# Third attention of a four-layer network: PSUM banks divided four to three instead of three to four, one pair of small transfers issued by another engine

## The chip, the cores and the metric

One NeuronCore of a Trainium2 chip runs the whole program in one launch. The metric is device time of that launch in microseconds, the median of several runs. The engines are PE (matrix product, writes PSUM), DVE (vector), ACT (activation functions, reads PSUM), POOL and SP (here it only issues transfers). Each engine runs its own instruction list in order and waits on semaphores. PSUM has eight banks; a bank of 128 partitions holds 512 float32 values of each.

## The reference, cut to what matters

The network has four layers of attention and a feed-forward part. The change lies in the third attention, run here with 8 sequences of 512 tokens, 16 heads of 8 values each, causal, with a learnt term for the distance between query and key:

```python
scores = jnp.einsum('bhqd,bhkd->bhqk', Q, K) / SCALE
scores = scores + jnp.einsum('bhqd,qkd->bhqk', Q, rel_k) / SCALE
scores = jnp.where(causal[None, None], scores, -jnp.inf)
attn = jax.nn.softmax(scores, axis=-1)
out = jnp.einsum('bhqk,bhkd->bhqd', attn, V)
out = out + jnp.einsum('bhqk,qkd->bhqd', attn, rel_v)
```

rel_k and rel_v are rows of a table, picked by the distance, which is held at 128 at most.

## The kernel before

`relative_heads` works through 64 pairs of heads (8 sequences of 8 pairs). `par` is the head of a pair, and each pair takes four steps `t`, one for each block of 128 tokens, so that there are 256 steps. Two pairs are a quad, which is what is attended to at once. All engines walk through the same steps, each with its own list; work for a pair is spread over many steps, and the lead is fixed by the code.

- Twenty-one steps ahead of a pair (`MAKE`), `relative` (L1078) makes its two relative products, one bank each. ACT copies both to SBUF (L1225), SP stores them to HBM (L1032) and four steps later reads them back askew into `BIAS` (L1039, four transfers).
- Nine steps ahead (`LEAD_R`), `scores` (L1089) makes the first scores of a step's block, one bank for each head, only for their row maxima. DVE adds BIAS to them and takes the maximum (L1192 for the far part, L1197 for the window and the result, which it reads out with a second instruction of the same line).
- Four steps ahead (`MINUS`) PE turns the pair's maxima (L1167) into one bank, ACT copies them to `MT` (L1241), and two transfers of 2 KB (L1045, SP) put them below the queries in `QS`, so that the next product subtracts them.
- In a step itself, `turned_scores` (L1098) puts BIAS, transposed, into a bank for each head (L1108, L1111) and adds the scores with keys as rows (L1117). With block 0 of a pair it first waits for the maxima to have landed (L1114). ACT takes the exponential (L1235).
- Nine to fourteen steps later PE makes the output (L1134 in two halves, L1143, L1151) in the bank `o_ps`, with DVE (L1213) in between; ACT copies it (L1247) and SP stores it (L1057).

Seven of the eight banks go to scores. `st_ps` has three, used in turn by the turned scores: number e = 2t + par waits until number e − 3 has been read by ACT. `s_ps` has four, used in turn by relative products ("r"), first scores ("s") and turned maxima ("m"), numbered through in the order in which PE makes them; `slot` (L1071) waits until the one four numbers back has been read, by ACT for r and m, by DVE for s. A pair takes eleven numbers in this order, with the step that they belong to:

```
t = 3 (mod 4): r0 r1 s s | t = 0: s s m | t = 1: s s | t = 2: s s
```

`relative` and `scores` ask for both of their banks before the first product. On PE, in each step, `relative` (if any) comes ahead of `scores`, that ahead of `turned_scores`, that ahead of the maxima and of the output.

On SP everything is in one list: with t = 0 (mod 4) the store of one pair (L1032), the four BIAS transfers of another (L1039) and the two of the maxima (L1045); with each sequence but the last two, one step later, four loads of the queries and keys two sequences on (L1022, 384 KB each); with each quad four output stores.

Of the kernel before, what the change touches and what calls it, by code (L numbers as in the profile page):

```python
# [11 lines left out]
ALU = mybir.AluOpType  # L12
ACT = mybir.ActivationFunctionType
AX = mybir.AxisListType

P = 128
B, S, D = 8, 512, 128
NT = B * S // P
TB = S // P
# [922 lines left out]
def relative_heads(nc, stage, ident, ident_bf, qd3, kd3, out_d, vall, skew_d, rel_k, tiles, spare):  # L942
# [5 lines left out]
    with Scope(nc, stage) as s:  # L948
# [5 lines left out]
        MT = s.sb("MT", [4, 2, S], BF16)  # L954
        VB = spare[:, 0:2 * S].rearrange("p (a f) -> p a f", a=2)
        RS = spare[:, 4 * S:8 * S].rearrange("p (a h c) -> p a h c", a=2, c=P)
        st_ps, s_ps, o_ps = s.ps("st_ps", [P, 3, S]), s.ps("s_ps", [P, 4, S]), s.ps("o_ps", [P, S])
        loaded = [s.sem("loaded0"), s.sem("loaded1")]
        scores_ready, max_ready, hilo = s.sem("scores_ready"), s.sem("max_ready"), s.sem("hilo")
        mt_ready, mt_copied = s.sem("mt_ready"), s.sem("mt_copied")  # L960
# [54 lines left out]
        @block.sync  # L1015
        def _(sp):
            def load(b):
                for t, d in ((QS, qd3), (KS, kd3)):
                    for par in range(2):
                        dst = t[64 * par:64 * par + KR6, b % 2, :]  # L1020
                        of = d[b].rearrange("r (g a t) -> r g a t", a=2, t=S)[:, :, par, :]
                        sp.dma_start(dst.rearrange("r (g t) -> r g t", t=S), of).then_inc(loaded[b % 2], 16)  # L1022

            sp.sem_inc(loaded[0], 16 * 4)
            load(1)
            for t in range(MAKE, END_R):
                k = pair_of(t, MAKE + 1)
                if k is not None:
                    sp.wait_ge(rel_copied, 2 * k + 2)
                    if k >= SLOTS_D:  # L1030
                        sp.wait_ge(bias_loaded[(k - SLOTS_D) % SLOTS_R], 16 * len(BIAS_WINDOWS) * ((k - SLOTS_D) // SLOTS_R + 1))
                    sp.dma_start(middle(k % SLOTS_D), RS[:, k % 2]).then_inc(rel_stored[k % SLOTS_D], 16)  # L1032
                k = pair_of(t, MAKE + 5)
                if k is not None:
                    sp.wait_ge(rel_stored[k % SLOTS_D], 16 * (k // SLOTS_D + 1))
                    if k >= SLOTS_R:
                        sp.wait_ge(st_ready, 2 * TB * (k - SLOTS_R + 1))
                    for r0, n, c0, m in BIAS_WINDOWS:
                        sp.dma_start(BIAS[r0:r0 + n, k % SLOTS_R, :, c0:c0 + m], window(k % SLOTS_D, r0, n, c0, m)  # L1039
                                     ).then_inc(bias_loaded[k % SLOTS_R], 16)  # L1040
                k = pair_of(t, MINUS)
                if k is not None:
                    sp.wait_ge(mt_copied, k + 1)
                    for par in range(2):
                        sp.dma_start(cols(QS, KR6 + MROWS, (k // 8) % 2, par, k % 8, 0, S)[KR6:KR6 + MROWS], MT[2 * par:2 * par + 2, k % 2, :]  # L1045
                                     ).then_inc(mt_loaded[k % 2], 16)
                b = batch_of(t, 33)
                if b is not None and b + 2 < B:
                    sp.wait_ge(st_ready, 64 * (b + 1))
                    load(b + 2)  # L1050
                T = quad_of(t, ATTEND_AT + TB)
                if T is not None:
                    b, u = T // 4, T % 4
                    sp.wait_ge(o_copied, T + 1)
                    for h in range(4):
                        to = bass.AP(out_d.tensor, out_d.offset + (b * H + 4 * u + h) * (HD + 1) * S, [[S, HD + 1], [1, S]])
                        sp.dma_start(to, OS[32 * h:32 * h + HD + 1, T % 2, :]).then_inc(o_stored[T % 2], 16)  # L1057
            for c in range(2):
                sp.wait_ge(o_stored[c], 16 * 4 * (NQ // 2))
# [10 lines left out]
        def _(pe):  # L1070
            def slot(kind, k):  # L1071

                r = ring[kind, k]
                if r >= 4:
                    pe.wait_ge(*freed(*users[r - 4]))
                return s_ps[:, r % 4, :]

            def relative(k):  # L1078
                b, g = k // 8, k % 8
# [18 lines left out]
            def turned_scores(t):  # L1098
                k, kb = t // TB, t % TB
                b, g = k // 8, k % 8  # L1100
                if kb == 0:
                    pe.wait_ge(bias_loaded[k % SLOTS_R], 16 * len(BIAS_WINDOWS) * (k // SLOTS_R + 1))
                q0 = kb * P
                for par in range(2):
                    e = 2 * t + par
                    if e >= 3:
                        pe.wait_ge(probs_ready, e - 2)
                    pe.matmul(st_ps[:, e % 3, q0:q0 + P], BIAS[:, k % SLOTS_R, TB * par + kb, P:2 * P], ident[:],  # L1108
                              start=True, stop=False, is_transpose=True, skip_group_check=True)
                    if kb + 1 < TB:  # L1110
                        pe.matmul(st_ps[:, e % 3, q0 + P:q0 + 2 * P], BIAS[:, k % SLOTS_R, TB * par + kb + 1, 0:P], ident[:],  # L1111
                                  start=False, stop=False, is_transpose=True, skip_group_check=True)
                if kb == 0:
                    pe.wait_ge(mt_loaded[k % 2], 16 * 2 * (k // 2 + 1))  # L1114
                for par in range(2):
                    e = 2 * t + par
                    pe.matmul(st_ps[:, e % 3, q0:S], cols(KS, KR6 + MROWS, b % 2, par, g, q0, P), cols(QS, KR6 + MROWS, b % 2, par, g, q0, S - q0),  # L1117
                              start=False, stop=True, skip_group_check=True).then_inc(st_ready, 1)

            def band(T, half):  # L1120
# [60 lines left out]
        def _(dve):  # L1181
            for t in range(MAKE, END_R):
                a = t + LEAD_R
                if 0 <= a < STEPS_R:
                    k, j = a // TB, a % TB
                    w, ww = (j + 1) * P, min((j + 1) * P, 2 * P)
                    if j == 0:
                        dve.wait_ge(bias_loaded[k % SLOTS_R], 16 * len(BIAS_WINDOWS) * (k // SLOTS_R + 1))
                    if w > ww:
                        for par in range(2):  # L1190
                            dve.wait_ge(scores_ready, 2 * a + par + 1)
                            dve.tensor_reduce(FAR[:, 2 * (j % 2) + par:2 * (j % 2) + par + 1], s_ps[:, ring["s", 2 * a + par] % 4, 0:w - ww], AX.X, ALU.max)  # L1192
                        dve.drain()
                    for par in range(2):
                        dve.wait_ge(scores_ready, 2 * a + par + 1)
                        win = s_ps[:, ring["s", 2 * a + par] % 4, w - ww:w]
                        dve.tensor_tensor_reduce(win, win, BIAS[:, k % SLOTS_R, TB * par + j, 2 * P - ww:2 * P], 1.0,  # L1197
                                                 FAR[:, 2 * (j % 2) + par:2 * (j % 2) + par + 1] if w > ww else -3.0e38,
                                                 ALU.add, ALU.max, NM[:, k % 2, j, par:par + 1]).then_inc(max_ready, 1)
                    if j == TB - 1:  # L1200
                        if k >= 2:
                            dve.wait_ge(mt_ready, k - 1)
                        dve.drain()
                        dve.tensor_copy(NMB[:, k % 2, :, :, 0], NM[:, k % 2])
                        dve.drain()
                        dve.tensor_tensor(NMB[:, k % 2, :, :, 1], NM[:, k % 2], NMB[:, k % 2, :, :, 0], ALU.subtract).then_inc(hilo, 1)
# [10 lines left out]
        def _(act):  # L1217
            for t in range(MAKE, END_R):
                k = pair_of(t, MAKE)
                if k is not None:  # L1220
                    if k >= 2:
                        act.wait_ge(rel_stored[(k - 2) % SLOTS_D], 16 * ((k - 2) // SLOTS_D + 1))
                    for par in range(2):
                        act.wait_ge(rel_ready, 2 * k + par + 1)
                        act.activation(RS[:, k % 2, TB * par:TB * par + TB].rearrange("p h c -> p (h c)"), s_ps[:, ring["r", 2 * k + par] % 4, :], ACT.Copy  # L1225
                                       ).then_inc(rel_copied, 1)
                if 0 <= t < STEPS_R:
                    k, kb = t // TB, t % TB
# [3 lines left out]
                    for par in range(2):  # L1232
                        e = 2 * t + par
                        act.wait_ge(st_ready, e + 1)
                        act.activation(probs(T, 2 * p + par, kb, kb * P, S - kb * P), st_ps[:, e % 3, kb * P:S], ACT.Exp).then_inc(probs_ready, 1)  # L1235
                k = pair_of(t, MINUS)
                if k is not None:
                    act.wait_ge(mt_ready, k + 1)
                    if k >= 2:
                        act.wait_ge(mt_loaded[k % 2], 16 * 2 * (k // 2))  # L1240
                    act.activation(MT[:, k % 2, :], s_ps[0:4, ring["m", k] % 4, :], ACT.Copy).then_inc(mt_copied, 1)  # L1241
                T = quad_of(t, ATTEND_AT + TB - 1)
                if T is not None:
                    act.wait_ge(pv_done, T + 1)
# [1696 lines left out]
```

## Time and profile before

| | |
|---|---|
| median of 3 runs | 3612.91 us (3604.38 to 3622.46) |
| profiled execution | 3603.58 us, of which the span is 3601.8 us |
| busy share of the span | PE 73%, DVE 61%, ACT 44%, POOL 24% |
| the third attention's steps | from 2222 to about 2775 us of the span |
| queue of SP's transfers there | 67.8% of the 16 DMA engines' time, 82.16 MB |

In a timeline each row is a run of equal instructions on one engine: where it starts, how long it lasts from the first start to the last end, and in brackets how long the engine had been idle ahead of it and who released it. PE is matrix products, PEld the loading of their weights, which runs beside them.

### The profile page before, as it was taken

The numbers are of one execution on the slowest core, as the hardware profiler recorded it, in microseconds if no ns is written. First come the engines' busy times: TensorE is split into PE (matmuls) and PEld (weight loads), VectorE is DVE, ScalarE is ACT, GpSimd is POOL, SyncE is SP. The second block draws the span as 40 slices with busy tenths as digits, with TensorE's granted clock in tenths as the row PEclk, the third lists the DMA queues.
The fourth block names the chain that finished last, engine by engine and source line by source line (L and its number), as shares of the span: only waits on it lengthen the run. The fifth ranks groups of instructions, "written<-read, shape, count | busy, mean of one in ns | idle before, by whom it ended". The sixth has DMA issues, their size and how long they took to land. (4 is left out here: it accounts for less than half of the span.)

```text
span 3601.8 us, 71139 instructions
## 1 busy us (share of the span) xinstructions
PE 2629.6 (73%) x26219; PEld 1488.6 (41%) x26283; DVE 2198.8 (61%) x4593; ACT 1586.3 (44%) x3977; POOL 859.6 (24%) x1125
## 2 busy tenths in 40 slices
PE   4788867577666777787777764888888419688886
PEld 2344435455443444444444432554454309622221
DVE  6676659454875566666666544665564513488885
ACT  3456632321223455554545523554554012176765
POOL 4100012222224444444444321000000060132220
PEclk8799978687887989999999976999999559888989
DMA  6322130000100000000000038777673362424331
GB/s 187 65 57 57 40 129 16 1 1 6 47 1 21 11 22 11 17 16 11 21 11 21 11 84 219 156 166 167 149 161 81 96 187 73 70 44 65 64 59 29
DMA packets 332596, 238.90 MB, mean 66 GB/s; under 512 B 58770, under 2 KB 307420, under 8 KB 332132
## 3 DMA queue, kind: packets, MB, share of 16 engines
q1 hardware_dynamic: 306884, 204.08, 25.2%
q0 software_dynamic: 9184, 21.03, 2.0%
q10 hardware_dynamic: 16192, 9.30, 0.9%
q8 instruction: 212, 3.47, 0.4%
q14 instruction: 124, 1.02, 0.1%
HBM read 117.38 MB, written 101.21 MB: 61 GB/s over the span
## 5 line engine op out<-in xcount | busy, mean ns | idle before, releaser
L860 DVE TENSOR_REDUCE a_soft_NM<-a_soft_s_ps 128x2 f32<-128x1024 f32 (+3 forms) x512 | 512.5, 1019 | 166.2 <-PE a_soft_s_ps L786 95.9
L906 ACT ACTIVATE a_soft_PTS<-a_soft_st_ps 128x512 f32<-128x512 f32 (+3 forms) x1024 | 458.2, 523 | 144.6 <-PE a_soft_st_ps L762 97.7
L757 PE MATMUL a_soft_st_ps<-a_soft_QS,a_soft_KS 50*128 50x512 bf16 (+4 forms) x1024 | 258.9, 366 | 46.1 <-ACT a_soft_PTS L906 25.3
L1235 ACT ACTIVATE a_soft_PTS<-a_soft_st_ps 128x512 f32<-128x512 f32 (+3 forms) x512 | 196.2, 438 | 206.2 <-PE a_soft_st_ps L1117 206.1
L799 PE MATMUL a_soft_o_ps<-a_soft_PTS,a_soft_VR 128*32 128x512 f32 (+3 forms) x2048 | 248.7, 560 | 0.1
L2520 POOL TENSOR_TENSOR f_run_QK<-f_run_QK,w_RAW 128x512 f32<-128x512 f32 x128 | 163.3, 1275 | 351.5 <-DVE w_RAW L2575 349.2
L2389 PE MATMUL f_run_ps<-f_WQKV,f_run_HT 128*128 128x512 f32 x384 | 229.3, 688 | 18.8 <-POOL f_run_HT L2513 10.6
L2713 ACT ACTIVATE f_run_PB<-f_run_ps,f_run_MX 128x128 f32<-128x128 f32 x512 | 179.8, 377 | 135.2 <-DVE f_run_MX L2597 135.2
L2366 PE MATMUL f_run_ps<-net_ident,f_run_PB 128*128 128x128 f32 x512 | 86.4, 325 | 154.5 <-DVE f_run_PB L2585 154.5
L2597 DVE TENSOR_REDUCE f_run_MX<-f_run_ps 128x8 f32<-128x1024 f32 x64 | 78.4, 1225 | 189.5 <-PE f_run_ps L2356 189.5
L757 PEld LDWEIGHTS a_soft_st_ps<-a_soft_QS,a_soft_KS 54*128 54x128 bf16 (+1 forms) x1024 | 71.8, 95 | 257.1 <-ACT a_soft_PTS L906 164.9
L2528 POOL TENSOR_TENSOR f_run_QK<-f_run_QK,f_run_RN 128x512 f32<-128x512 f32 x128 | 168.9, 1319 | 31.6 <-issue 17.9
L781 PE MATMUL a_soft_s_ps<-a_soft_QS,a_soft_KS 48*128 48x512 bf16 x512 | 124.4, 417 | 51.2 <-DVE a_soft_NM L860 28.5
L1192 DVE TENSOR_REDUCE a_soft_FAR<-a_soft_s_ps 128x1 f32<-128x128 f32 (+1 forms) x256 | 79.7, 353 | 117.0 <-PE a_soft_s_ps L1095 116.8
L2366 PEld LDWEIGHTS f_run_ps<-net_ident,f_run_PB 128*128 128x128 f32 x512 | 69.1, 163 | 198.2 <-issue 198.2
L2570 DVE TENSOR_TENSOR f_run_QK<-f_run_ps,f_TAB 128x512 f32<-128x512 f32 x128 | 88.2, 689 | 96.9 <-PE f_run_ps L2395 61.2
L1066 POOL COPY a_VR<-net_XN 128x128 f32<-128x128 f32 x32 | 9.4, 294 | 565.9 <-PE a_soft_o_ps L1151 559.2
L1197 DVE CUSTOM_DVE_ANT_0 a_soft_s_ps<-a_soft_s_ps,a_BIAS 128x128 f32<-128x128 f32 (+1 forms) x256 | 86.8, 382 | 91.6 <-PE a_soft_s_ps L1095 60.4
L781 PE MATMUL a_soft_s_ps<-a_soft_KS,a_soft_QS 52*128 52x128 bf16 (+3 forms) x512 | 106.1, 321 | 48.2 <-DMA a_soft_KS<-a_alibi_bf 36.4
L1108 PE MATMUL a_soft_st_ps<-net_ident,a_BIAS 128*128 128x128 f32 x512 | 138.2, 309 | 0.1
L2671 ACT ACTIVATE f_run_SQ<-f_run_ps 128x512 f32<-128x512 f32 x128 | 78.3, 611 | 117.0 <-PE f_run_ps L2389 112.4
L1197 DVE CUSTOM_DVE_ANT_0 a_soft_s_ps<-a_soft_s_ps,a_BIAS,a_soft_FAR 128x256 f32<-128x256 f32 x256 | 115.2, 491 | 14.7
(421 smaller groups left out, 6326.9 us busy)
## 6 DMA issues: line engine op xcount, KB each, us to landing
a_BIAS<-skew_d SPq DMA_DIRECT2D x256, 159.0 KB, 4.4
skew_d<-net_XNT SPq DMA_DIRECT2D x64, 512.0 KB, 3.6
query_rows_d<-a_proj_PARTS SPq DMA_DIRECT2D x96, 128.0 KB, 3.3
key_rows_d<-a_proj_PARTS SPq DMA_DIRECT2D x96, 128.0 KB, 3.6
a_soft_QS<-query_rows_d SPq DMA_DIRECT2D x32, 384.0 KB, 8.2
f_run_V<-f_run_V SPq DMA_DIRECT2D x16, 512.0 KB, 4.5
heads_d<-a_soft_OS SPq DMA_DIRECT2D x384, 18.0 KB
query_rows_d<-a_proj_PARTS POOLq DMA_DIRECT2D x48, 128.0 KB, 3.3
```

The lines of the kernel that those rows point to most:

```text
L757: last = pe.matmul(st_ps[:, e % 3, q0:S], cols(KS, KX, buf, par, g, kb * P, P), cols(QS, KX, buf, par, g, q0, S - q0), start=True, stop=fu ...
L781: last = pe.matmul(out[:, 0:w], cols(x, KA, b % 2, par, g, j * P, P), cols(y, KA, b % 2, par, g, 0, w), start=True, stop=full, skip_group_ ...
L799: last = pe.matmul(o_ps[32 * h:32 * h + 32, q0:S], VR[:, T % 2, h, kb, :], PTS[:, T % 2, h, kb, q0:S], start=(kb == 0), stop=(kb == TB - 1 ...
L860: dve.tensor_reduce(NM[:, T % 2, j, p, :], s_ps[:, ring["s", a] % 2, :, 0:width(j)], AX.X, ALU.max, negate=True).then_inc(max_ready, 1)
L906: act.activation(PTS[:, T % 2, 2 * p + par, kb, q0:S], st_ps[:, e % 3, q0:S], ACT.Exp, scale=scale).then_inc(probs_ready, 1)
L1197: dve.tensor_tensor_reduce(win, win, BIAS[:, k % SLOTS_R, TB * par + j, 2 * P - ww:2 * P], 1.0, FAR[:, 2 * (j % 2) + par:2 * (j % 2) + par ...
L1235: act.activation(probs(T, 2 * p + par, kb, kb * P, S - kb * P), st_ps[:, e % 3, kb * P:S], ACT.Exp).then_inc(probs_ready, 1)
L2366: last = pe.transpose(halves[h // 4][:, (h % 4) * P:(h % 4 + 1) * P], PB[:, j % 2, h, :], ident[:])
L2389: pe.matmul(out, HT[:, j * P:(j + 1) * P], WQKV[:, v // B, i * LINNER:(i + 1) * LINNER], start=True, stop=True).then_inc(m["q_ready"], 1)
L2520: pool.tensor_tensor(QK[:, j, i, :], QK[:, j, i, :], T2[:, i, :], ALU.add).then_inc(m["added"], 1)
L2528: pool.tensor_tensor(heads(QK[:, j, i, :]), heads(QK[:, j, i, :]), bcast(RN[:, j, i, :], 64), ALU.mult).then_inc(m["qk_scaled"], 1)
L2713: last = act.activation(PB[:, j % 2, h, :], ps[:, where["s", v, j] + h // 4, (h % 4) * P:(h % 4 + 1) * P], ACT.Exp, bias=MX[:, j % 2, h:h ...
```

## The change

`st_ps` gets four banks and `s_ps` three. All numbers modulo 3 and 4 change with that: turned scores wait for e − 4, and r, s and m for the one three numbers back. The two transfers of the maxima move from SP's list into ACT's, right behind the copy that they read, with a wait for that copy.

```diff
-        st_ps, s_ps, o_ps = s.ps("st_ps", [P, 3, S]), s.ps("s_ps", [P, 4, S]), s.ps("o_ps", [P, S])
+        st_ps, s_ps, o_ps = s.ps("st_ps", [P, 4, S]), s.ps("s_ps", [P, 3, S]), s.ps("o_ps", [P, S])
...
-                k = pair_of(t, MINUS)
-                if k is not None:
-                    sp.wait_ge(mt_copied, k + 1)
-                    for par in range(2):
-                        sp.dma_start(cols(QS, KR6 + MROWS, (k // 8) % 2, par, k % 8, 0, S)[KR6:KR6 + MROWS], MT[2 * par:2 * par + 2, k % 2, :]
-                                     ).then_inc(mt_loaded[k % 2], 16)
...
-                if r >= 4:
-                    pe.wait_ge(*freed(*users[r - 4]))
-                return s_ps[:, r % 4, :]
+                if r >= 3:
+                    pe.wait_ge(*freed(*users[r - 3]))
+                return s_ps[:, r % 3, :]
...
-                    if e >= 3:
-                        pe.wait_ge(probs_ready, e - 2)
-                    pe.matmul(st_ps[:, e % 3, q0:q0 + P], BIAS[:, k % SLOTS_R, TB * par + kb, P:2 * P], ident[:],
+                    if e >= 4:
+                        pe.wait_ge(probs_ready, e - 3)
+                    pe.matmul(st_ps[:, e % 4, q0:q0 + P], BIAS[:, k % SLOTS_R, TB * par + kb, P:2 * P], ident[:],
...
-                    act.activation(MT[:, k % 2, :], s_ps[0:4, ring["m", k] % 4, :], ACT.Copy).then_inc(mt_copied, 1)
+                    act.activation(MT[:, k % 2, :], s_ps[0:4, ring["m", k] % 3, :], ACT.Copy).then_inc(mt_copied, 1)
+                    act.wait_ge(mt_copied, k + 1)
+                    for par in range(2):
+                        act.dma_start(cols(QS, KR6 + MROWS, (k // 8) % 2, par, k % 8, 0, S)[KR6:KR6 + MROWS], MT[2 * par:2 * par + 2, k % 2, :]
+                                      ).then_inc(mt_loaded[k % 2], 16)
```

The other lines of the diff put the new numbers of banks into DVE's and ACT's reads.

## Rows read from the trace of the kernel before

**Rows 1.** Stretch table: busy us, instructions of each engine; granted clock, DMA share, GB/s.
```profile
2669.40:2769.00 99.60, 92.20 (x1717) 52.47 (x1714) 61.14 (x257) 53.77 (x135) 1.76 (x6) 1.00 0.48 109
```
**Rows 2.** Waits, 2222 to 2775 us: engine, line, for whom; total us, times, longest.
```profile
PE a_soft_s_ps L1095 <- ACT net_XNT L1225: 24.8, 29, 0.9
...
PE a_soft_st_ps L1117 <- DMA a_QS<-a_soft_MT: 22.3, 6, 5.0
...
PEld a_soft_st_ps L1108 <- ACT a_soft_PTS L1235: 9.3, 36, 0.6
...
PE a_soft_o_ps L1143 <- DVE net_XNT L1213: 8.4, 20, 0.7
...
PE a_soft_o_ps L1134 <- issue: 7.6, 7, 1.8
```
**Rows 3.** Timeline of PE: start, length, line; first and last of six sequence changes.
```profile
2294.30 0.39 PE L1117 MATMUL a_soft_st_ps<-a_QS,a_KS 50*128 50x512 bf16 x2
2306.90 0.61 PE L1117 MATMUL a_soft_st_ps<-a_QS,a_KS 50*128 50x512 bf16 x2 [4.55 <-DMA a_QS<-a_soft_MT]
2316.59 0.39 PE L1117 MATMUL a_soft_st_ps<-a_QS,a_KS 50*128 50x512 bf16 x2
...
2652.69 0.39 PE L1117 MATMUL a_soft_st_ps<-a_QS,a_KS 50*128 50x512 bf16 x2
2664.72 0.61 PE L1117 MATMUL a_soft_st_ps<-a_QS,a_KS 50*128 50x512 bf16 x2
```
**Rows 4.** Timeline of ACT at the first of these changes: the copy of maxima.
```profile
2295.76 0.57 ACT L1241 ACTIVATE a_soft_MT<-a_soft_s_ps 4x512 bf16<-4x512 f32 x1
```
**Rows 5.** Timeline of SP's queue, same stretch.
```profile
2293.60 8.74 SPq L1039 DMA_DIRECT2D a_BIAS<-skew_d  x4
2302.39 1.31 SPq L1045 DMA_DIRECT2D a_QS<-a_soft_MT  x2
```
**Rows 6.** Stretch table as in rows 1, around the end of that wait.
```profile
2304.00:2310.80 6.80, 3.90 (x54) 2.26 (x58) 1.45 (x6) 2.36 (x5) 0.00 (x0) 0.50 1.05 230
```
**Rows 7.** Timeline of an undisturbed quad, around the first half's relative products.
```profile
2680.24 0.22 PE L1095 MATMUL a_soft_s_ps<-a_KS,a_QS 48*128 48x128 bf16 x2
2680.64 1.08 ACT L1225 ACTIVATE net_XNT<-a_soft_s_ps 128x512 f32<-128x512 f32 x2
2681.86 0.28 PE L1095 MATMUL a_soft_s_ps<-a_KS,a_QS 48*128 48x256 bf16 x2 [0.87 <-ACT net_XNT L1225]
2682.17 0.43 DVE L1197 CUSTOM_DVE_ANT_0 a_soft_s_ps<-a_soft_s_ps,a_BIAS 128x256 f32<-128x256 f32 x1 [0.94 <-PE a_soft_s_ps L1095]
...
2697.89 0.28 PE L1095 MATMUL a_soft_s_ps<-a_KS,a_QS 48*128 48x256 bf16 x2 [0.87 <-ACT net_XNT L1225]
```
**Rows 8.** Timeline of the same quad, around the second half's relative products.
```profile
2687.76 0.23 PE L1095 MATMUL a_soft_s_ps<-a_KS,a_QS 48*128 48x128 bf16 x2
2687.91 0.60 ACT L1225 ACTIVATE net_XNT<-a_soft_s_ps 128x512 f32<-128x512 f32 x1 [0.65 <-PE a_soft_s_ps L1084]
2688.90 1.07 PE L1143 MATMUL a_soft_o_ps<-a_soft_PTS,a_VR 128*32 128x512 f32 x8 [0.38 <-DVE net_XNT L1213]
```
**Rows 9.** Timeline of ACT, its first exponentials after a copy of maxima.
```profile
2686.59 0.66 ACT L1235 ACTIVATE a_soft_PTS<-a_soft_st_ps 128x256 f32<-128x256 f32 x2 [1.16 <-PE a_soft_st_ps L1117]
```
**Rows 10.** Instructions of tile a_soft_MT: duration ns min/median/max, first and last start us.
```profile
L1045 SPq DMA_DIRECT2D a_QS<-a_soft_MT x128: 562/579/687, 2219.1 to 2763.8; - x128
```
**Rows 11.** Timeline of ACT's and SP's queues at the start of the program.
```profile
3.48 3.13 ACTq L260 DMA_DIRECT2D net_X<-in_L_attn_x  x3
3.87 0.84 SPq L178 DMA_DIRECT2D a_bias<-in_L_attn_b_qkv  x2
```
**Rows 12.** Transfers issued from 2286 to 2304 us: count, KB each, median us to landing.
```profile
a_BIAS<-skew_d SPq DMA_DIRECT2D x8, 159.0 KB, 7.3
```
**Rows 13.** Timeline of DVE: first block of the pair whose BIAS that was.
```profile
2314.56 0.29 DVE L1197 CUSTOM_DVE_ANT_0 a_soft_s_ps<-a_soft_s_ps,a_BIAS 128x128 f32<-128x128 f32 x1
2314.76 0.14 DVE L1197 DVE_READ_ACCUMULATOR2_ANT a_soft_NM<- 128x1 f32 x1
```

## What the change is expected to do to the time

> **What bounds the kernel now.** The change touches one stage, so I read that stage alone. First the stretch table: in an undisturbed 99.6 us of it PE is busy for 92.2 at the full clock, DVE for 61 and ACT for 54 [rows 1]. PE sets the pace there; what the change is worth shows in PE's waits. The list of waits names those that stop PE itself [rows 2]: 24.8 us in 29 waits of the first scores for ACT's copies of relative products, 22.3 us in six waits of L1117 for the maxima's transfer, 8.4 us in 20 waits of L1143 for DVE, and 7.6 us in gaps put down to issue. The reader is to see two kinds: a small one that recurs with each quad (29 and 20 times in 32 quads), and six large ones.
>
> The six lie where SP has just issued four 384 KB loads for the sequence after next. The timelines of the first show it: ACT has copied the maxima by 2295.76 + 0.57 = 2296.33 [rows 4], but SP is still issuing four BIAS transfers, which take 8.74 us from 2293.60, and comes to the maxima at 2302.39 [rows 5]. PE gets them at 2306.90 [rows 3]. So it isn't the transfer that is slow but the place in SP's list. After the wait the granted clock stands at 0.50, the lower of the two levels (1.2 GHz), for a stretch of 6.8 us [rows 6]; PE had waited 4.55 us before.
>
> **What the transfers' move takes away.** An undisturbed quad repeats after 2697.89 − 2681.86 = 16.03 us [rows 7], 8.01 for each pair. At the first change of sequence a pair takes 2306.90 − 2294.30 = 12.60 us and the next, at the lower clock, 2316.59 − 2306.90 = 9.69 [rows 3]. The six disturbed pairs (the last 2664.72 − 2652.69 = 12.03) exceed 8.01 by 25.3 us in all, the six behind them by 12.2 (1.7 for the first): 37.5 us. From ACT's list the transfers would be issued from 2296.4 to about 2297.6. PE would want them at 2294.30 + 8.01 = 2302.3, which leaves 4.7 us; behind SP's backlog they took 2306.90 − 2303.70 = 3.2 us from the end of their issue [rows 3, 5]. So the wait goes, and with it the stretch at the lower clock. I take 37.5. The bounds: 25 if the pairs behind stay long, 40 if the start of the stage, which I leave at nothing, gains too.
>
> **What the three banks add.** Counting three back in the order of a pair (r0 r1 s s | s s m | s s | s s), the second "s" of the step with relative products now needs r0, made just before in the same step. Before, it needed a number of the step ahead. `scores` asks for both banks first, so PE stands from the end of `relative` until ACT has copied r0, in every pair, with `turned_scores` queued behind it.
>
> First half of a quad: ACT's copies start at 2680.64, one lasts 0.60 [rows 7, 8]; from the end of the second (2680.64 + 1.08) to PE's next product it is 0.14 [rows 7]. The first scores move from 2680.24 to 2680.64 + 0.60 + 0.14 = 2681.38, 1.14 later. But PE stands already behind this step: the next scores wait until 2681.86 for the second copy, idle for 0.87. That wait is replaced by another: they now need DVE's maximum of the product at 2681.38. DVE starts 0.31 after a product (2682.17 after 2681.86) [rows 7] and has the maximum of a 128-wide block 0.34 later (2314.56 to 2314.90) [rows 13]; with 0.14 that is 2682.17. So 0.31 more, not 1.14.
>
> Second half: everything is 0.31 later, the first copy ends at 2687.91 + 0.31 + 0.60, and the scores start at 2688.96 instead of 2687.76, 1.20 later [rows 8]. Behind them L1143 was idle for 0.38 until DVE had released it; that takes up 0.38. A quad grows by 0.82, and by 1.20 where that wait isn't there. It is there in 20 quads [rows 2]; of 31 (the first quad is run-in) 11 lack it: 20 x 0.82 + 11 x 1.20 = 29.6 us. The bounds: 31 x 0.31 = 10 if what follows takes up the second half's delay, and 31 x (1.14 + 1.20 − 0.31) = 63 if nothing is taken up at all. I take 29.6, since the rows of both halves give it directly. The other numbers wait for DVE's work of a step before or for ACT's copy of the maxima two steps before, and in the rows' quad these are done by the time PE comes.
>
> **What the four banks give.** PE's weight loads of L1108 waited for ACT 36 times, 9.3 us in all, PE's products not at all [rows 2]: between 0 and 9.3 us; I take 0, because a load's wait beside a running product costs nothing. Their use is as cover: a turned score now needs exponentials two steps old, not one.
>
> **What the issue costs ACT.** Two issues took 0.579 us each on SP [rows 10], 1.2 us with the gaps. On ACT they delay the exponentials of block 1. ACT then has idle time of 1.16 us before those of block 2 [rows 9] and of 0.65 before its copies [rows 8]: 1.8 us of cover, so nothing, with the fourth bank keeping PE from the delayed exponentials. Without the cover each tenth of a us costs 64 x 0.1 = 6.4 us, because PE now waits for the copy that follows. SP loses 1.2 us in each pair, which nothing waits for elsewhere.
>
> The start-up shows what two queues do to each other: three ACT issues take 3.13 us while SP issues two in 0.84 beside them [rows 11]. The queue that is held up is held up by itself. The Trainium skill (DMA: Bandwidth & Descriptors, Queues, rings and completion order, and Issuing engines are not separate DMA queues) speaks against the change: SP's and ACT's rings lie on the same 16 DMA engines, without a descriptor generator of their own, and a second issuer saves issue time alone. By that rule ACT could be held as SP is at a change of sequence, which is the third rival; rows 11 show the other case, if under a lighter load.
>
> **The sum.** −37.5 + 29.6 = −8 us. The profiled execution took 3603.6 us, of which 3601.8 are the span; it would take 3596. The median of the runs lies 9.3 above it at 3612.9, so I put the new median at 3605, 0.2% faster. Its own range is 3595 to 3616. A measurement of this kernel can tell about 0.5% (18 us) from no change.
>
> **The rivals.**
> - *More comes back.* The gaps of 7.6 us put down to issue lie in L1134 [rows 2], just ahead of the new wait. If PE's list is filled up while it stands, they vanish, and the 11 quads then cost 0.82 each: −37.5 + 31 x 0.82 − 7.6 = −20, 3593. With bounds on the run-in and the weight loads, down to 3584. For it: the quads without a wait for DVE are as many as such gaps could make. Against: PE stands behind L1134, not ahead of it.
> - *BIAS is next late.* SP's four transfers at a change of sequence still take 8.74 us; the last is issued at about 2301.2, and with 7.3 to landing [rows 12] it is there at 2308.5. DVE took it at 2314.56 [rows 13], which without the stall of 4.6 + 1.7 would be 2308.3. On the edge; at 3 us for each change 18 us of the gain go: 3623. Against: SP starts those transfers 1.2 us earlier without the maxima, and the added waits give DVE 0.4 us for each pair.
> - *ACT's issue is held, too* (the slower side). If issues share what holds SP for 8.74 us, then the maxima still land late, none of the 37.5 us is gained, and the 29.6 stay: 3642. The point from which it decides: at a change of sequence the landing may end 4.7 us after the issue at the usual price, of which 3.2 are used; an issue held by more than 1.5 us brings the wait back. Against it rows 11.
> - *It doesn't do what it says* is not open: the same-step wait for r0 follows from the order of the numbers.
>
> **How the numbers follow.** My forecast 0.45, more back 0.22, BIAS 0.13, ACT held 0.20. Within 0.5%: 0.40 + 0.05 + 0.09 + 0.02 = 0.56. Faster by more: 0.05 + 0.17 = 0.22. Slower by more: 0.04 + 0.18 = 0.22. The range of 3584 to 3636 holds the first three cases and a part of the fourth; it leaves out some 0.15 above and little below.
>
> **What would show it.** Of the profile after: no wait of L1117 for the maxima's transfer, no stretch at clock 0.50 in this stage, pairs at a change of sequence as long as others; PE's waits for L1225 64 times at L1095 in the step of the relative products, some 0.9 us each; undisturbed quads of 16.8 us, not 16.03; ACT's two issues at 0.6 us each. Wrong would be the loss if quads stay at 16.3 or reach 17.5, the gain if L1117 still waits for a transfer or DVE for BIAS, and the cover if exponentials or copies start late behind ACT's issues.

## The result, and the profile after

The changed kernel takes 3620.99 us (median of 22 runs, 3607.31 to 3634.86) beside 3611.47 for the kernel before (22 runs on the same chip, 3602.66 to 3622.46): a ratio of 1.0029, 95% interval 1.002 to 1.0038. I had put it at 0.2% faster; it is 0.3% slower: within the 0.5% that I had taken for no change, but on the other side, and the interval leaves out 1. The profiled execution took 3617.8 us, 3616.0 of them the span, which is 14.2 above the span before. Lines move by 6: the old L1117 is L1111, L1095 is L1089, L1151 is L1145, L1225 is L1219.

The stretch table of the kernel after, columns as in [rows 1], first for the stretch of [rows 1], then for the 6.8 us behind the gap shown further down:

```profile
2669.40:2769.00 99.60, 86.76 (x1567) 49.79 (x1567) 60.21 (x257) 51.30 (x125) 1.76 (x6) 0.97 0.58 131
...
2597.90:2604.70 6.80, 6.06 (x60) 3.41 (x64) 2.92 (x14) 3.29 (x9) 0.00 (x0) 0.50 0.81 186
```

PE is busy for 86.8 us of the 99.6, not 92.2. This stretch now holds the gap at 2671.53 shown further down and the low clock behind it, so not all of that is steady: in the undisturbed 42.0 us from 2685.85 PE is busy for 37.1, 88% where it was 93%. The list of waits of the kernel after, over the third attention, columns as in [rows 2]:

```profile
PE a_soft_s_ps L1089 <- ACT net_XNT L1219: 53.2, 59, 1.2
...
PE a_soft_o_ps L1128 <- issue: 6.6, 7, 1.7
...
PE a_soft_o_ps L1145 <- issue: 5.1, 2, 2.6
...
PEld a_soft_st_ps L1102 <- ACT a_soft_PTS L1229: 3.1, 11, 0.6
PE a_soft_st_ps L1111 <- DMA a_QS<-a_soft_MT: 3.1, 6, 0.8
PE a_soft_o_ps L1137 <- DVE net_XNT L1207: 2.7, 4, 0.9
```

Both sides of the bargain are there. The transfer's 22.3 us became 3.1, the wait for DVE 8.4 became 2.7, and the wait for ACT's copies rose from 24.8 us in 29 waits to 53.2 in 59, near the 64 that were forecast. What was not foreseen is the line of L1145, 5.1 us in two gaps put down to issue, which means that the profile shows nothing that PE waited for.

PE's timeline after, the first change of sequence and an undisturbed quad:

```profile
2298.08 0.39 PE L1111 MATMUL a_soft_st_ps<-a_QS,a_KS 50*128 50x512 bf16 x2
...
2306.96 0.39 PE L1111 MATMUL a_soft_st_ps<-a_QS,a_KS 50*128 50x512 bf16 x2 [0.35 <-DMA a_QS<-a_soft_MT]
...
2315.76 0.39 PE L1111 MATMUL a_soft_st_ps<-a_QS,a_KS 50*128 50x512 bf16 x2 [0.37 <-DMA a_QS<-a_soft_MT]
...
2325.37 0.39 PE L1111 MATMUL a_soft_st_ps<-a_QS,a_KS 50*128 50x512 bf16 x2
...
2702.68 0.39 PE L1111 MATMUL a_soft_st_ps<-a_QS,a_KS 50*128 50x512 bf16 x2
...
2709.37 0.23 PE L1089 MATMUL a_soft_s_ps<-a_KS,a_QS 48*128 48x128 bf16 x2 [0.97 <-ACT net_XNT L1219]
...
2711.04 0.39 PE L1111 MATMUL a_soft_st_ps<-a_QS,a_KS 50*128 50x512 bf16 x2
...
2717.01 0.23 PE L1089 MATMUL a_soft_s_ps<-a_KS,a_QS 48*128 48x128 bf16 x2 [0.84 <-ACT net_XNT L1219]
...
2719.50 0.39 PE L1111 MATMUL a_soft_st_ps<-a_QS,a_KS 50*128 50x512 bf16 x2
```

The quad is 2719.50 − 2702.68 = 16.82 us, against 16.03 [rows 7], with a wait for r0's copy in each half. [Rows 3] start with the tenth of these products, which is here the one at 2306.96: from there the first change takes 8.80 + 9.61 us where [rows 3] gave 12.60 + 9.69. ACT's and SP's queues in the kernel after, at that change:

```profile
2300.13 1.17 ACTq L1238 DMA_DIRECT2D a_QS<-a_soft_MT  x2
...
2309.01 1.18 ACTq L1238 DMA_DIRECT2D a_QS<-a_soft_MT  x2
```
```profile
2304.90 9.33 SPq L1039 DMA_DIRECT2D a_BIAS<-skew_d  x4
```

ACT issues its two in 1.18 us at 2309.01, inside the 9.33 us in which SP is held. DVE has no wait for BIAS in the list.

### The profile page after: what moved, and what is told of

It is laid out like the page before. It is cut to its first block and busy times, and to the rows that moved or that the text cites. A ratio compares the mean times of both kernels' runs of the same rounds, so it can differ in the third digit from the quotient of the medians.

```text
span 3616.0 us, 71204 instructions
## 1 busy us (share of the span) xinstructions
PE 2639.4 (73%) x26283; PEld 1488.2 (41%) x26283; DVE 2200.0 (61%) x4593; ACT 1593.3 (44%) x3977; POOL 859.7 (24%) x1125
## 3 DMA queue, kind: packets, MB, share of 16 engines
q1 hardware_dynamic: 306372, 203.82, 25.4%
q0 software_dynamic: 9184, 21.03, 2.1%
## 5 line engine op out<-in xcount | busy, mean ns | idle before, releaser
L757 PE MATMUL a_soft_st_ps<-a_soft_QS,a_soft_KS 50*128 50x512 bf16 (+4 forms) x1024 | 259.6, 367 | 47.0 <-ACT a_soft_PTS L906 25.8
L2711 ACT ACTIVATE f_run_PB<-f_run_ps,f_run_MX 128x128 f32<-128x128 f32 x512 | 179.8, 378 | 135.5 <-DVE f_run_MX L2595 135.5
L1089 PE MATMUL a_soft_s_ps<-a_KS,a_QS 48*128 48x128 bf16 (+3 forms) x512 | 83.1, 317 | 66.1 <-ACT net_XNT L1219 54.9
```

Source lines behind the costliest of these rows:

```text
L757: last = pe.matmul(st_ps[:, e % 3, q0:S], cols(KS, KX, buf, par, g, kb * P, P), cols(QS, KX, buf, par, g, q0, S - q0), start=True, stop=fu ...
L2711: last = act.activation(PB[:, j % 2, h, :], ps[:, where["s", v, j] + h // 4, (h % 4) * P:(h % 4 + 1) * P], ACT.Exp, bias=MX[:, j % 2, h:h ...
```

## An account by pairs

The stage can be split by the starts of the first block's products, as in [rows 3], into the run-in (first relative product to the fourth such start), the twelve pairs at and behind the six changes of sequence (the tenth and eleventh, and so on by eights), and the other 48. Every run of this study stands in the table. "Quad" is the undisturbed one; "low" counts the stretches at clock 0.50 behind the run-in and ahead of the stage's end. All times are us; the ratio is to the kernel before measured beside it, and where the text gives a run's gain in per cent or in us "by the ratio", it is this one; medians differ from it by up to 3 us.

| kernel | PSUM banks (turned / first) | maxima issued by | median | ratio, 95% | run-in | 12 pairs | 48 pairs | quad | low |
|---|---|---|---|---|---|---|---|---|---|
| before | 3 / 4 | SP | 3611.47 | | 54.5 | 133.7 | 388.3 | 16.02 | 6 |
| b_again (one run) | 3 / 4 | SP | 3603.43 | | 58.4 | 135.5 | 386.6 | 16.02 | 6 |
| after | 4 / 3 | ACT | 3620.99 | 1.0029, 1.002 to 1.0038 | 63.7 | 116.8 | 408.9 | 16.82 | 4 |
| e1_move_only | 3 / 4 | ACT | 3594.83 | 0.9957, 0.9942 to 0.9973 | 58.8 | 118.2 | 395.7 | 16.40 | 4 |
| e2_banks_only | 4 / 3 | SP | 3636.39 | 1.0083, 1.0068 to 1.0097 | 63.2 | 132.4 | 412.7 | 16.82 | 12 |
| e3_pool_43 | 4 / 3 | POOL | 3632.09 | 1.0069, 1.0053 to 1.0085 | 63.2 | 121.3 | 423.4 | 16.82 | 10 |
| e4_pool_34 | 3 / 4 | POOL | 3595.92 | 0.9971, 0.996 to 0.9982 | 58.4 | 123.6 | 392.3 | 16.02 | 7 |
| e5_turned_first | 4 / 3 | ACT | 3616.64 | 1.0013, 0.9998 to 1.0028 | 61.7 | 112.8 | 413.4 | 16.38 | 9 |
| e6_no_loads | 4 / 3 | ACT | 3604.32 | 0.9989, 0.9975 to 1.0003 | 63.9 | 104.1 | 411.7 | 16.82 | 4 |
| e8_act_late | 3 / 4 | ACT, a step later | 3593.27 | 0.9949, 0.9932 to 0.9966 | 59.1 | 119.0 | 388.2 | 16.02 | 6 |
| e9_act_late_turned | 3 / 4 | ACT, a step later | 3603.61 | 0.9982, 0.997 to 0.9995 | 58.4 | 125.7 | 395.0 | 16.09 | 8 |
| e10_loads_apart | 3 / 4 | ACT, a step later | 3587.83 | 0.9942, 0.9921 to 0.9963 | 55.2 | 116.9 | 393.1 | 16.09 | 6 |

After less before: +9.2 in the run-in, −16.9 in the twelve pairs, +20.6 in the 48: 12.9 us longer on these two profiles, of which about 4 are chance (below); the medians say 9.5.

## The experiments

**The kernel before again.** b_again is the kernel before, profiled a second time, to tell the change from chance in the one execution that I worked from.

> The kernel before once more, for its profile. If the early rise of the granted clock in its run-in (2229 us, against 2239 to 2251 in the changed kernel and in the four variants so far) belongs to the kernel, the stretch from the first to the fourth L1117 of block 0 takes 22 us again and PE waits there for the maxima; if it was chance, 26 to 28 us. The pair at the last change of sequence should again be long without a wait for the maxima, as in the first profile (a gap of 3.3 us at L1151 put down to issue).

The quad is the same to 0.01 us and the span to 0.2; and the last change again has no wait for the transfer, but a gap of 3.5 us at L1151 put down to issue. The run-in took 3.9 us more (table). The like differences of other profiles are read with that in mind.

**The two halves alone.** e1_move_only has the banks of the kernel before and the transfers of the kernel after; e2_banks_only the reverse.

```diff
 e1_move_only, against the kernel after
-        st_ps, s_ps, o_ps = s.ps("st_ps", [P, 4, S]), s.ps("s_ps", [P, 3, S]), s.ps("o_ps", [P, S])
+        st_ps, s_ps, o_ps = s.ps("st_ps", [P, 3, S]), s.ps("s_ps", [P, 4, S]), s.ps("o_ps", [P, S])
...
 e2_banks_only, against the kernel after: the transfers back in SP's list
+                k = pair_of(t, MINUS)
+                if k is not None:
+                    sp.wait_ge(mt_copied, k + 1)
...
-                    act.wait_ge(mt_copied, k + 1)
...
```

> Banks as before (three and four), the maxima's two transfers from ACT. Theory (the run-in's and the quads' loss belong to the banks, the gain to the transfers' move): run-in as before (first L1117 near 2224 us), no wait of L1117 for the maxima at a change of sequence, pairs there as in the changed kernel (22 us gained), and in each quad a smaller loss of 0.2 to 0.8 us, since with three banks the turned scores of block 2 wait for exponentials that ACT delays by 1.2 us: 6 to 25 us. Together -16 to +3 us against before. Rival (ACT's issue is what lengthens the quads and the run-in): quads at 16.8 us and the first L1117 near 2228 us, as in the changed kernel.

> Banks as in the changed kernel (four and three), the transfers on SP as before. Theory: quads of 16.8 us, a run-in some 9 us longer than before, and the six waits of L1117 for the maxima as before: 25 + 9 = 34 us slower than before, ratio 1.009. Rival (ACT's issue): quads at 16.0 us and the old run-in, ratio 1.000.

By the ratios the move alone gains 0.43%, 15.5 us; the banks alone cost 0.83%, 30 us. Together they would make +14.5, and the change measures +10.5 (0.29%), which the intervals allow. The move's gain here is net of what ACT's issue costs with three turned-score banks (below), which the change doesn't pay. Two waits of e1_move_only's list (columns as in [rows 2]):

```profile
PE a_soft_st_ps L1102 <- ACT a_soft_PTS L1229: 10.7, 28, 0.7
...
PE a_soft_st_ps L1111 <- DMA a_QS<-a_soft_MT: 6.8, 5, 1.8
```

With three turned-score banks ACT's issue does cost: PE stands 28 times for exponentials that come late behind it, and the quad is 16.40. With four banks the quad is 16.82 whoever issues (after, e2, e3). So the fourth bank covers ACT's issue, and the whole 0.80 us belongs to the three banks of the others. The same list of e2_banks_only:

```profile
PE a_soft_s_ps L1095 <- ACT net_XNT L1225: 52.8, 59, 1.0
...
PE a_soft_st_ps L1117 <- DMA a_QS<-a_soft_MT: 15.1, 5, 3.8
```

**Another issuer.** e3_pool_43 and e4_pool_34 let POOL issue the maxima, in either division of the banks.

```diff
+            for t in range(MAKE, END_R):
+                k = pair_of(t, MINUS)
+                if k is not None:
+                    pool.wait_ge(mt_copied, k + 1)
+                    for par in range(2):
+                        pool.dma_start(cols(QS, KR6 + MROWS, (k // 8) % 2, par, k % 8, 0, S)[KR6:KR6 + MROWS], MT[2 * par:2 * par + 2, k % 2, :]
+                                       ).then_inc(mt_loaded[k % 2], 16)
...
```

> Banks as in the changed kernel (four and three), the transfers from POOL's list, which has almost nothing else in this stage, so that ACT issues none. Theory (ACT's issue is covered): the same quads of 16.8 us and the same time as the changed kernel within 5 us. Rival (ACT's issue costs): quads nearer to 16.0 us and 15 to 25 us faster than the changed kernel.

> Banks as before (three and four), the transfers from POOL's list. Theory: quads of 16.0 us and the run-in as before, the six waits gone: 22 us faster than before, up to 37 if nothing else is late at the changes of sequence; ratio 0.990 to 0.994. Rival (the four banks of the turned scores are worth something by themselves): no more than 10 us faster.

The quads came as ACT's issue being free would have it, 16.82 and 16.02. The totals did not: POOL with three score banks is 0.4% slower than ACT, the other 48 pairs take 14.5 us more and the clock falls ten times; with four it gains 0.29%, less than the 0.6 to 1.0% expected. PE still waits for the transfer in both, 9.6 us in seven waits (e3) and 13.0 in nine (e4). POOL's queue took 4096 packets more for these 128 transfers (13280, not 9184, in the page's list of queues), 32 each; ACT's has 512 fewer without them, 4 each. That these cause the difference was not tried.

**The order within a step.** e5_turned_first has PE do the turned scores ahead of the first scores in the one step in four that holds relative products, so that it has work while ACT copies r0.

```diff
+                if 0 <= t < STEPS_R and t % TB == TB - 1:
+                    turned_scores(t)
                 if 0 <= t + LEAD_R < STEPS_R:
                     scores(t + LEAD_R)
-                if 0 <= t < STEPS_R:
+                if 0 <= t < STEPS_R and t % TB != TB - 1:
                     turned_scores(t)
```

> The changed kernel, but in the step with relative products PE makes the turned scores ahead of the first scores, so that ACT's copy of r0 runs beside them. Theory (the steady loss is the same-step wait for r0): quads of 16.3 to 16.4 us instead of 16.83, some 13 to 15 us faster than the changed kernel. Rival (three banks lengthen the quads through DVE's maxima in other steps): quads stay at 16.8.

The quad came back from 16.82 to 16.38, so over half of what the three banks cost in a quad is the place of the first scores right behind the relative products. But the total fell by 0.16% only, some 6 us by the ratio: the stage has nine low stretches, six of them outside the twelve pairs, and the 48 pairs take 4.5 us more than in the kernel after instead of less. Of the 48, one takes 13.81 us: it is the pair just ahead of the twelve, and in it lie two of the low stretches and a gap of 1.9 us at L1137 put down to issue, right behind the issue of the first change's loads (2298.07 to 2300.84). So up to 5.4 us of the 48 belong to that change rather than to the steady pairs.

**Without the loads.** e6_no_loads is the kernel after without the four 384 KB loads at each change.

```diff
-                    load(b + 2)
+                    sp.sem_inc(loaded[b % 2], 16 * 4)
```

> The changed kernel without the four loads at each change of sequence (the semaphore is raised in their place; from the third sequence on it computes with the first two's queries and keys). Theory (what is left at the changes of sequence, 15.8 us over undisturbed pairs, comes from the loads' traffic): the twelve pairs there take 101 us instead of 117, the gaps of 2.6 us at L1145 and the stretches at clock 0.50 there go, 16 us faster than the changed kernel. Rival (the gaps belong to PE's list and fall there anyway): gaps and time stay within 5 us.

0.4% faster than the change by the ratios, and of the twelve pairs only 104.1 − 12 x 8.41 = 3.2 us remain above the undisturbed ones. What is left of PE's gaps put down to issue, in e6_no_loads' list of waits, and nothing of L1111 or L1145:

```profile
PE a_soft_o_ps L1128 <- issue: 8.2, 9, 1.4
...
PE a_soft_s_ps L1078 <- issue: 0.5, 1, 0.5
```

So most of what the change left of the stall at the changes of sequence, 12.7 of 15.8 us, comes with the loads, the gaps at L1145 too. The low clock doesn't go altogether: four stretches of 3.4 us remain, one of them at a change (2517.0).

**The move without its cost.** e8_act_late has the banks of the kernel before and lets ACT issue a step later, behind the exponentials of block 1, where it idles.

```diff
-                k = pair_of(t, MINUS)
+                k = pair_of(t, MINUS + 1)
                 if k is not None:
...
                     act.wait_ge(mt_copied, k + 1)
                     for par in range(2):
                         act.dma_start(cols(QS, KR6 + MROWS, (k // 8) % 2, par, k % 8, 0, S)[KR6:KR6 + MROWS], MT[2 * par:2 * par + 2, k % 2, :]
...
+                k = pair_of(t, MINUS)
+                if k is not None:
+                    act.wait_ge(mt_ready, k + 1)
...
```

> Banks as before (three and four), the maxima's transfers on ACT, but a step later, behind the exponentials of block 1, where ACT has 1.2 us to spare. Theory: the waits of the turned scores for exponentials (10.7 us in 28 waits with the transfers right behind the copy) go, quads of 16.0 us, changes of sequence as in the other variants: 20 to 25 us faster than before, ratio 0.993 to 0.995. Rival (the later issue makes the maxima late): waits of L1117 for the transfer return, no faster than the variant with the issue right behind the copy (0.9957).

The quad is 16.02 again and the kernel 0.51% faster than before. The list of waits of e8_act_late:

```profile
PE a_soft_s_ps L1089 <- ACT net_XNT L1219: 24.3, 28, 0.9
...
PE a_soft_st_ps L1111 <- DMA a_QS<-a_soft_MT: 10.3, 6, 2.2
...
PE a_soft_o_ps L1145 <- issue: 4.1, 1, 4.1
```

The 24.8 us of [rows 2] are back in place of 53.2. The later issue brings 1.4 to 2.2 us of the transfer's wait back at five of the changes, and at the last the gap at L1145 is still there.

**Two more steps from there.** e9_act_late_turned is e8_act_late with the turned scores ahead of the first scores in the step behind the relative products, to fill the 24.3 us; e10_loads_apart spreads the four loads over steps 33, 35, 37 and 38 of a sequence.

```diff
 e9_act_late_turned, against e8_act_late
+                if 0 <= t < STEPS_R and t % TB == 0:
+                    turned_scores(t)
...
 e10_loads_apart, against e9_act_late_turned
-                b = batch_of(t, 33)
-                if b is not None and b + 2 < B:
-                    sp.wait_ge(st_ready, 64 * (b + 1))
-                    load(b + 2)
+                for i in range(4):
+                    b = batch_of(t, (33, 35, 37, 38)[i])
+                    if b is not None and b + 2 < B:
+                        if i == 0:
+                            sp.wait_ge(st_ready, 64 * (b + 1))
+                        load(b + 2, i)
```

> Banks as before, the maxima's transfers on ACT a step later, and in the step with block 0 of a pair PE makes the turned scores ahead of the first scores, so that the 28 waits of L1095 for ACT's second copy (23.5 us in the variant with the later issue alone) have work to lie beside. Theory (these waits are on PE's path in the kernel before as the same-step wait is in the changed one): quads of 15.2 us instead of 16.0, 20 us faster than the variant with the later issue alone, ratio to before 0.989. Rival (the maxima, wanted 0.9 us earlier, are next late): waits of L1117 for the transfer in most pairs, ratio no better than 0.994.

> The same, and the four loads of a change of sequence are issued two steps apart (the last after one) instead of in a row. Theory (SP's backlog and the gaps at L1145 come from the four loads standing together): the twelve pairs at the changes of sequence take some 10 us less than with the loads in a row, without waits for the maxima there. Rival (the traffic as a whole is what delays): no change within 3 us.

Three lines of e9_act_late_turned's list of waits:

```profile
PE a_soft_st_ps L1102 <- ACT a_soft_PTS L1231: 15.7, 27, 0.6
...
PE a_soft_st_ps L1111 <- DMA a_QS<-a_soft_MT: 13.1, 6, 2.8
...
PE a_soft_s_ps L1089 <- DVE a_soft_NM L1193: 10.1, 34, 0.4
```

The reordering gained nothing: the 24.3 us for ACT's copies went, and 15.7 for ACT's exponentials and 10.1 for DVE came, 25.8. The quad is 16.09 and the total is worse than e8's by 0.33%. Spreading the loads then gave 0.4%, about 15 us. The list of waits of e10_loads_apart:

```profile
PE a_soft_st_ps L1104 <- ACT a_soft_PTS L1233: 16.3, 28, 0.6
...
PE a_soft_o_ps L1130 <- issue: 11.4, 9, 3.0
...
PE a_soft_st_ps L1113 <- DMA a_QS<-a_soft_MT: 7.1, 5, 3.6
```

The twelve pairs take 8.8 us less, near the 10 expected, but the waits for the maxima do not go: 7.1 us in five, the longest 3.6. Nor does PE's long gap: it no longer lies at L1145, but one of 3.0 us stands at L1130 at the last change. At 3587.83 us, 0.58% below the kernel before, it is the fastest measured, though its interval overlaps e8's. e8 with the loads spread was not run.

## Why the prediction missed

**What bounds the kernel, and where SP's place in the list counts: right.** PE's waits decided, and the transfers gained by leaving SP's list.

**The three banks' price, 29.6 us: right in place, a little high in size.** The waits for L1219 come 59 times, 0.90 us on average, where some 0.9 were expected 64 times, and the quad is 16.82 where 16.84 was expected. That it came within 0.02 us is in part luck: the two halves grew by 0.37 and 0.43 us (7.99 and 8.03 before, 8.36 and 8.46 after), where 0.31 and 0.51 were worked out. By pairs, the 48 took 20.6 us more, and the twelve had 12 x 0.4 = 4.8 of it on the same footing: 25.4, or 0.85 for each of the 30 quads between. The 1.20 us put on eleven quads does not show in that mean. The banks alone cost 30 us by the ratio (e2); the rest of that lies in the run-in.

**The four banks and ACT's issue at nothing: right, and one hangs on the other.** Without the fourth bank the issue costs 0.38 us a quad (e1), because PE meets the delayed exponentials.

**The gain of 37.5 us: the step that failed.** On a base of 8.41 us for a pair, the twelve pairs still hold 116.8 − 12 x 8.41 = 15.8 us of excess; before, on 8.01, they held 37.5. So 21.7 came back, and from e2 to the kernel after the ratios give 0.54%, about 19.5 us. The prediction took the whole excess as the transfer's. It said that there are six such waits, at six changes; but the six in [rows 2] are one of 1.23 us in the run-in and five at changes (4.55, 3.39, 4.05, 4.08 and 4.97). The last pair of [rows 3], at 2664.72, has no wait for the transfer in its brackets, which was to be seen. What made it long stands in the timeline of PE, kernel before, a few lines above it:

```profile
2657.03 0.84 PE L1151 MATMUL a_soft_o_ps<-net_XNT,a_band_sum 128*32 128x128 f32 x24
2661.13 0.43 PE L1151 MATMUL a_soft_o_ps<-net_XNT,a_band_sum 128*32 128x128 f32 x8 [3.27 <-issue]
```

That gap and the low clock behind it, 12.03 + 9.96 − 16.02 = 6.0 us of the 37.5, the change didn't touch. The timeline of PE after shows it there again, and the like one change earlier, where before a wait of 4.97 us for the transfer stood:

```profile
2593.49 0.40 PE L1145 MATMUL a_soft_o_ps<-net_XNT,a_band_sum 128*32 128x128 f32 x7
...
2596.45 0.92 PE L1145 MATMUL a_soft_o_ps<-net_XNT,a_band_sum 128*32 128x128 f32 x25 [2.56 <-issue]
...
2668.14 0.83 PE L1145 MATMUL a_soft_o_ps<-net_XNT,a_band_sum 128*32 128x128 f32 x23
2671.53 0.49 PE L1145 MATMUL a_soft_o_ps<-net_XNT,a_band_sum 128*32 128x128 f32 x9 [2.56 <-issue]
```

The two changes hold 5.0 and 5.2 of the 15.8 us; the other four hold 5.6 together, in waits of under 0.8 us for the transfer, a gap, and low clock. The stretch table's second row above is the low clock behind the first of the two. What they have in common e6_no_loads tells.

**The transfer's margin: right in sign, thin in fact.** I had 4.7 us from the end of the issue to the time when PE would want the maxima, and took the transfer to need 3.2 of them. At the first change it takes 2315.76 − (2309.01 + 1.18) = 5.6 us for the pair that was held before, and 2306.96 − (2300.13 + 1.17) = 5.7 for the one ahead of it: the spare time is used up, with waits of 0.37 and 0.35.

**ACT held as SP is: fell.** ACT's two issues take 1.18 us in the midst of SP's 9.33, and PE's six waits for a late landing are of 0.3 to 0.8 us, not 4. The Trainium skill (DMA: Bandwidth & Descriptors, Issuing engines are not separate DMA queues) has a second issuer save the sequencer's time alone. Here that time was most of the wait, since SP was held for 8.74 us before [rows 5] and is for 9.33 after. The Trainium skill (the same page, Queues, rings and completion order) also has each DMA engine go round the queues that have work, packet by packet. The trace agrees so far that ACT's two, issued 4.1 us behind the first of SP's four, were there by 2315.76, and that first one at 2304.90 + 11.3 = 2316.2. Its row among the transfers issued from 2304.6 to 2308 us, columns as in [rows 12]:

```profile
a_BIAS<-skew_d SPq DMA_DIRECT2D x1, 159.0 KB, 11.3
```

**BIAS next late: fell.** No wait of DVE for it, though SP's four still take 9.33 us.

**More comes back: fell.** The gaps of L1134 (now L1128) stayed at 6.6 us.

**The run-in at nothing: wrong by some 5 us.** All five runs with three score banks need 61.7 to 63.9 us, the six with four in the other runs 55.2 to 59.1. In the profile of before it was 54.5, b_again took 58.4. The stretch tables of both, the kernel before and then b_again, columns as in [rows 1]:

```profile
2228.00:2239.00 11.00, 9.09 (x81) 5.12 (x79) 8.28 (x39) 7.53 (x20) 0.00 (x0) 0.96 0.61 150
```
```profile
2228.00:2239.00 11.00, 10.74 (x65) 5.39 (x67) 6.42 (x28) 6.15 (x15) 0.00 (x0) 0.50 0.76 176
```

The clock rose earlier in that one execution. So about 4 of the 9.2 us more that the kernel after takes are chance of the profile that I worked from, and 5 are the three banks', which I hadn't priced.

**The sum.** Forecast −37.5 + 29.6 + 0 = −8. Measured on pairs −21.7 + 25.4 + 5.3 = +9.0; the medians say +9.5. Had the 37.5 come back in full, the sum would be −6.8 in spite of the run-in. The forecast had "no stretch at clock 0.50" as a sign; four remain, two of them behind the gaps at L1145.

Open is why PE stands at L1145. An instruction transfer of 16 KB is in flight in both stretches, beside DMA engines that are full, which fits a PE short of instructions; but such transfers are common (69 in 553 us of the kernel before), and this was read from the trace and not tested apart from the loads. That the gap lies at L1137 in e5 and at L1130 in e10 says only that it isn't bound to L1145. Open too is why e2, e3 and e5, all with three score banks, lose the clock four to six times outside the twelve pairs, where the kernel before never does and the kernel after once.

## What to carry to other kernels

Read the bracket of each long instance before you count it as removable: a total of six waits over six changes was five and one, and the sixth change had another cause, as had what lay behind one of the five. Count buffers against the order inside a step: a ring one shorter turned a dependency of the step before into one of the same step, and that price could be worked out to 0.82 us a quad, measured 0.80, though its halves were each off by 0.06 to 0.08. A small transfer that PE waits for belongs on the queue of an engine that isn't held by bulk loads, at a point where that engine idles (e8), and bulk loads were better spread (e10, 0.4% on e9), though the waits at the changes did not go with it.

## What I had not expected of the hardware

SP was held for 9.33 us in issuing four transfers that take 2.75 elsewhere in the same trace, while ACT's issues beside it kept their 1.18. One program's run-in took 54.5 and 58.4 us in two executions, with the granted clock at 0.96 and 0.50 over the same 11 us, while the spans, 3601.8 and 3601.6, agree. And taking out the waits of one kind brought out another just as large where reordering was all that was done (e9: 24.3 us of waits for 25.8).
